# A nine-tap recurrent convolution in fp32: outer taps without their zero columns, 34 stream columns an image instead of 36

### What is the reference?

```python
def conv_row(row):
    return jax.lax.conv_general_dilated(row, w, window_strides=(1,), padding=[(4, 4)],
                                        dimension_numbers=('NCH', 'OIH', 'NCH'))
def step(carry, x_row):
    inp = x_row + carry
    out = jax.nn.relu(conv_row(inp) + bias[None, :, None])
    return (out, out)
...
x = x + _L0_conv_ref(_gn(x), L0_conv_kernel, L0_conv_bias)
```

### What does the change do?

All-zero padding columns are no longer stored or multiplied. K becomes U, 34 stream columns an image, so that the padding at both ends of a row is gone from the streams, the planes and the normalised rows. The middle block (t = 1) needs no shift and comes first; it covers all output columns asked for and starts the accumulation. The blocks t = 0 and t = 2 leave out the one output column in each image whose input would have been padding. In full steps a middle product's matmuls go from 272, 272, 272 columns to 272, 264, 264; an end product's from 264, 264, 264 to 264, 264, 256. The numbers of matmuls and of instructions stay. The offsets D move by one column, since column 0 of a plane is no longer padding.

```diff
-    K = U + BLOCKS - 1
+    K = U
     S = G * K
     PLANE = S + 2
...
-        D = (PLANE - 1, 2 * PLANE - 1, 0, PLANE, 2 * PLANE)
+        D = (PLANE, 2 * PLANE, 1, PLANE + 1, 2 * PLANE + 1)
         F2, F1 = 3 * PLANE, 4 * PLANE
...
             def blocks_of(bank, i, stream, images, first, end, onto=False):
-                for t in range(BLOCKS):
-                    last = products(by_image(bank[:, 0:S])[:, images, 0:end - first], w[:, i, t, :],
-                                    by_image(stream)[:, images, t + first:t + end],
-                                    not onto and t == 0, t == BLOCKS - 1)
+                for t in (1, 0, 2):
+                    lo, hi = max(first, 1 - t), min(end, U + 1 - t)
+                    last = products(by_image(bank[:, 0:S])[:, images, lo - first:hi - first], w[:, i, t, :],
+                                    by_image(stream)[:, images, lo + t - 1:hi + t - 1],
+                                    not onto and t == 1, t == BLOCKS - 1)
                 return last
```

### What did one profiled run look like?

How to read it: one execution, slowest core, us unless ns; L and a number is a source line. 1 busy time by engine, 2 the same in 40 slices (tenths; PEclk the granted TensorE clock), 3 DMA queues, 4 the chain that set the end, 5 groups by cost and what they waited for, 6 DMA issues and landing times.

```text
span 2063.0 us, 28137 instructions
## 1 busy us (share of the span) xinstructions
PE 1985.0 (96%) x8806; PEld 1646.0 (80%) x8806; DVE 1846.3 (89%) x3444; ACT 1602.9 (78%) x2910; POOL 555.1 (27%) x301
## 2 busy tenths in 40 slices
PE   1599999999999999999999999999999999999998
PEld 0478888888888888888888888888888888888887
DVE  5889999999999999999999999999999999999997
ACT  6788998997888878987798889888656665666553
POOL 1022222222222222222222222222222222222222
PEclk6799999999999999999999999999999999999999
DMA  9946655566556545665565655566223423342322
GB/s 389 366 145 193 209 180 177 193 214 218 179 177 202 172 146 170 205 192 174 167 200 190 192 162 168 175 190 221 96 96 129 159 96 112 126 145 96 120 96 72
DMA packets 220627, 356.30 MB, mean 173 GB/s; under 512 B 8384, under 2 KB 203968, under 8 KB 220480
## 3 DMA queue, kind: packets, MB, share of 16 engines
q1 hardware_dynamic: 220480, 354.51, 52.4%
HBM read 236.52 MB, written 117.96 MB: 172 GB/s over the span
## 4 chain that ended last, share of the span: by engine, by line
PE 93%; DVE 2%; DMA 2%; ACT 1%; issue 1%; SPq 0%; DVEq 0%; POOLq 0%; POOL 0%; ACTq 0%
PE y_ps L421 55%; PE one_ps L421 19%; PE minus_ps L421 19%; DMA xr<-in_x 2%; DVE bn L707 1%; ACT xn L536 1%; ACT unused L584 1%; DVE z L810 0%; DVE e L820 0%; ACT unused L593 0%; DVE y_ps L796 0%; DVE part L782 0%; ACT positive L564 0%; SPq L302 0%; DVE y_ps L786 0%
## 5 line engine op out<-in xcount | busy, mean ns | idle before, releaser
L411 POOL TENSOR_TENSOR xr<-positive,xr 128x800 f32<-128x800 f32 (+1 forms) x292 | 544.9, 1866 | 1503.0 <-DVE middle L831 1095.3
L421 PE MATMUL y_ps<-ends,w 128*128 128x264 f32 (+1 forms) x3504 | 795.9, 382 | 1.9 <-DVE ends L845 1.9
L536 ACT ACTIVATE xn<-xr,norm 128x102 f32<-128x102 f32 x1520 | 776.5, 585 | 4.5 <-DVE norm L769 4.5
L421 PEld LDWEIGHTS y_ps<-ends,w 128*128 128x128 f32 x3504 | 651.7, 188 | 122.2 <-issue 2.8
L421 PE MATMUL y_ps<-e,w 128*128 128x272 f32 (+1 forms) x1752 | 446.2, 390 | 10.7 <-DVE e L820 6.3
L421 PE MATMUL one_ps<-middle,w 128*128 128x272 f32 (+1 forms) x1752 | 446.0, 390 | 6.6 <-ACT plus_one L548 6.6
L421 PE MATMUL minus_ps<-middle,w 128*128 128x272 f32 (+1 forms) x1752 | 444.3, 389 | 0.0
L421 PEld LDWEIGHTS y_ps<-e,w 128*128 128x128 f32 x1752 | 328.0, 189 | 82.4 <-DVE e L820 10.0
L561 ACT ACTIVATE positive<-y_ps 128x272 f32<-128x272 f32 (+1 forms) x292 | 155.6, 533 | 304.2 <-DVE z L810 288.6
L421 PEld LDWEIGHTS one_ps<-middle,w 128*128 128x128 f32 x1752 | 328.6, 190 | 77.4 <-issue 7.1
L810 DVE SCALAR_TENSOR_TENSOR z<-y_ps,xn 128x864 f32<-128x864 f32 (+1 forms) x284 | 296.4, 1044 | 102.4 <-PE y_ps L421 99.0
(11 more groups left out here) (65 smaller groups left out, 688.1 us busy)
## 6 DMA issues: line engine op xcount, KB each, us to landing
xr<-in_x SPq DMA_DIRECT2D x96, 1200.0 KB, 8.8
out<-xr SPq DMA_DIRECT2D x95, 1200.0 KB, 6.4
stat_in<-in_x SPq DMA_DIRECT2D x116, 900.0 KB, 5.6
xr<-in_x SPq DMA_DIRECT2D x12, 900.0 KB, 12.7
out<-xr SPq DMA_DIRECT2D x3, 400.0 KB, 3.7
xr<-in_taps SPq DMA_DIRECT2D x1, 576.0 KB, 15.1
bias_col<-in_bias SPq DMA_DIRECT2D x1, 0.5 KB, 16.6
```

The costliest lines, as they stand in the source:

```text
L411: nc.gpsimd.tensor_tensor(x_row(c, n, lo, hi), positive[lane][:, lo:hi, :], x_row(c, n, lo, hi), ALU.add).then_inc(row_final[lane], 1)
L421: return nc.tensor.matmul(bank, weight, moving, start=start, stop=stop, skip_group_check=True)
L536: last = nc.scalar.activation(rows_n, rows, ACT.Identity, scale=norm[c][:, g % 2, 0, b:b + 1], bias=norm[c][:, g % 2, 1, b:b + 1])
```

### What were the times without the change?

| | before |
|---|---|
| time, median of 3 runs | 2064.23 us (2063.59 to 2065.5) |
| profiled execution: own time / span | 2064.77 us / 2063.0 us |
| TensorE matmul busy | 1985.0 us, 96% of the span, 8806 instructions |
| TensorE weight load busy (overlaps matmul) | 1646.0 us, 80% |
| VectorE busy | 1846.3 us, 89% |
| ScalarE busy | 1602.9 us, 78% |
| GpSimd busy | 555.1 us, 27% |
| mean granted TensorE clock | 0.985 |
| chain of waits that ended last, by engine | PE 93%, DVE 2%, DMA 2%, ACT 1%, issue 1% |
| the same chain, its largest lines | y_ps L421 55%, one_ps L421 19%, minus_ps L421 19% |

### What did the forecast say?

TensorE was taken to bound the kernel where the change acts. 288 lane steps x 0.107 us = 31 us off its path, the start-up of about 110 us unchanged: 2064.2 - 31 = 2033 us, range 2028 to 2043.

### Did it help?

Run time went down by 1.5%.

The changed kernel takes 2033.01 us (median of 4 runs, 2031.54 to 2033.2) where the kernel before takes 2063.91 us on the same chip (4 runs, 2063.57 to 2065.5): 30.9 us less, ratio 0.9847, 95% interval 0.983 to 0.9864. The time forecast was 2033 us.

What follows compares the result with a forecast made beforehand.

Steps and rivals of the forecast that it cites:

- A column taken from TensorE comes off the end: From 250 to 1000 us TensorE is busy 749.90 of 750 us, so its savings shorten the kernel unless another engine becomes slower.
- 0.84 ns a column, almost nothing fixed, both instructions of a matmul shrink: TensorE's matmul price: 264 columns take 222.5 ns, 272 take 228 ns; 128 columns less save about 107 ns a lane step.
- The strongest way to the other side: Gaps or shifted accumulation cost TensorE 8 ns in each of 5840 instructions: 47 us more, near 2080 us; chance of slower 0.03.
- The milder way: ScalarE's long reads make TensorE wait, which returns part of the gain; no size or chance of its own given.
- VectorE's shorter work moves nothing by itself, but keeps VectorE from becoming the limit: VectorE's L810 and five stream operations shrink by 0.2 us a lane step; VectorE already waits 0.34 us for TensorE before L810.
- the shares of busy time over a long stretch: From 250 to 1000 us, before the change: TensorE busy 749.90 of 750 us, VectorE at 91%, ScalarE at 87%.
- The sum of the columns: On TensorE, 64 columns less a full lane step, about 107 ns, times 288 lane steps: 31 us off.

Runs made afterwards that it cites:

- run 216: Not a run's number: "as one run 216 ns" means 256 columns read unbroken. Kernel with columns alone left out, streams read as one unbroken run: 2035.41 us.

### Why was the prediction right?

**The main cause.** TensorE bounds the kernel and pays by the column. Its 60 instructions in a step of both lanes have 256 columns less between them, at 0.833 ns each (2 cycles at a granted clock of 1.00, which is 2.4 GHz): 213 ns a step, 31 us over the 144 full steps' worth of work. Measured: the steady step fell by 220 ns, from 13.597 to 13.377 us, and the kernel from 2063.9 to 2033.0 us, 30.9 us less. The 7 ns above the columns' price come from the closer layout (below).

**"A column taken from TensorE comes off the end."** Held. TensorE stayed busy for 749.9 of 750 us. Leaving the columns out of the matmuls with everything else as before already took the kernel to 2038.8 us. Shortening only VectorE's work, with all columns multiplied, took it to 2061.4 us.

**"0.84 ns a column, almost nothing fixed, both instructions of a matmul shrink."** Held. Instructions of 272, 264 and 256 columns start 229.2, 222.5 and 216.2 ns apart. Some 2.5 ns of each are fixed and stayed, since no instruction was removed.

**The strongest way to the other side: a fixed cost for gaps or for shifted accumulation.** It did not come. The shifted 264-column instructions with gaps between images take 222.5 ns, as the unshifted ones do, and with every matmul made one unbroken run the steady step was 13.377 us, the same. The Trainium skill, Advanced Engine Details and Errata, "PSUM Cachelines", says that any non-contiguous access pattern significantly slows down matmuls. A gap of one or two fp32 columns after every 32 or 33 did not here; the measurement decides. The milder way, that ScalarE makes TensorE wait, did not come either: VectorE waited longer for ScalarE's plus_one (37.3 us in all, before 4.6 us), but TensorE's steady step still became shorter by the price of all its columns.

**"VectorE's shorter work moves nothing by itself, but keeps VectorE from becoming the limit."** The sizes were right (50 and 33 ns less an operation, forecast 51 and 34), and this step was right only in part. By itself, with the closer layout, it moved 2 us: 1 us is the layout's (7 ns in each steady step), 0.9 us came in the few steps of each group that also do the group statistics. And with the columns gone it is worth more: with the changed kernel's matmuls but VectorE's operations as long as before, the kernel took 2035.9 us in place of 2033.0. About half of these 3 us lie in the full steps with statistics, in which TensorE waits for VectorE (5.84 against 5.75 us in one such stretch); of those the shares of busy time over a long stretch, from which the forecast argued, say nothing. The other half is not explained; the first full step began 1.7 us later in that kernel's profile, and this start moves from kernel to kernel.

**What the prediction did not see.** The layout has a share of its own. With 36 columns from image to image the 256-column instructions took 220.8 ns and not 216.2, 37 ns a step or 5 us in all. The 264-column end instructions of the kernel before paid a little too, 222.8 ns and not 222.5. With the streams read as one unbroken run, and PSUM still written at a distance of 36, they took 216 ns; so it is the read from SBUF. One of the two parts of the change alone gave 24.6 us, the other 2.1 us, both together 30.9 us. The sum of the columns came out right because the change also moved to 34, which the forecast had not counted on: that much is luck. Why 36 costs and 34 does not is open. The Trainium skill, SBUF — State Buffer, "Specifications (TRN2)", speaks of 16-byte lines of which each needs at least two hits for full bandwidth. 36 fp32 columns are exactly nine such lines, so that an offset which leaves one element alone in a line does so in every image, and 34 are eight and a half. The kernel before, at 36, reads its 264-column end streams at four offsets: the two that leave one element alone, counted from the stream's start, took 223.8 and 223.0 ns an instruction, the other two 222.5 ns. That points the same way, but it is at most 1.3 ns of the 4.6 ns that 256 columns paid, so the lines are not shown to be the cause.

**How far it carries.** ScalarE rose to 87.7% (forecast 88%), without harm. With 80 further matmul columns left out of a lane's step the kernel came down by 26.8 us, where the price of the columns alone says 38. The prices held, but TensorE now stood ahead of lane 0's end products until VectorE had written their input, at 71 ns a step. The changed kernel has, by an estimate from the timelines of single steps, about 0.14 us of slack there in a step of 13.38 us.

### What carries over to other kernels?

Where matmuls follow one another without a gap, price a change by the column, from two shapes in the trace, and count the columns of every instruction; what is left is a fixed part that only fewer instructions remove. Then look for the steps that differ from the steady one (here those with statistics): a second engine at 90% can be free in most steps and the limit in a few. And before the next cut of the same kind, take the slack from the timeline, as the time from the feeding operation's end to the product's start, less the lead at which the product just stops being delayed: about 0.14 us were left here, and a cut of 0.27 us ran into it.

### What did the runs show of the hardware?

- An fp32 matmul with 128 x 128 weights is two instructions, each 0.833 ns a column plus some 2.5 ns, from 256 to 272 columns at a granted clock of 1.00 (216.2, 222.5, 229.2 ns); 248 columns took some 210 ns. Weight loads of some 190 ns stayed hidden behind them.
- Accumulating onto a shifted part of a PSUM bank, or starting with the block that covers the whole, costs no more than plain accumulation (222.5 ns for 264 columns either way).
- The distance between the pieces of a stream in SBUF can change a matmul's price: pieces of 32 fp32 elements at a distance of 36 cost 220.8 ns for 256 columns, at a distance of 34 216.2 ns, and as one run 216 ns. Pieces of 33 elements at a distance of 36 cost 222.5 to 223.8 ns for 264 columns, by the offset of their start; why is open.
